# A fused attention and gated feed-forward layer: waits at four stage turns split by bank, and the last two loads of Wd multiplied token tile by token tile

**Profiler page.** How to read it: one execution, slowest core, us unless ns; L and a number is a source line. 1 busy time by engine, 2 the same in 40 slices (tenths; PEclk the granted TensorE clock), 3 DMA queues, 4 the chain that set the end, 5 groups by cost and what they waited for, 6 DMA issues and landing times.

```text
span 2617.8 us, 39235 instructions; the slowest of 8 cores (2607.7 to 2617.8 us)
## 1 busy us (share of the span) xinstructions
PE 2546.4 (97%) x14368; PEld 1284.9 (49%) x14368; DVE 1284.6 (49%) x2114; ACT 1203.3 (46%) x1127; POOL 373.3 (14%) x451
## 2 busy tenths in 40 slices
PE   5979999999999999999999999999999999999998
PEld 2534455555555555555555444444444444444443
DVE  3355355655555555556666423667667660101011
ACT  4657344444444444557776401544545443323231
POOL 0000000000000000000000000554554551000000
PEclk9989999999999999999999999999999999999999
DMA  8553613223331325522432567656565568867581
GB/s 202 164 142 129 170 58 89 85 66 86 90 89 29 101 65 121 149 76 54 94 82 53 131 109 153 109 87 111 101 117 109 103 115 211 180 139 153 97 177 41
DMA packets 114379, 290.46 MB, mean 111 GB/s; under 512 B 10896, under 2 KB 52368, under 8 KB 109584
## 3 DMA queue, kind: packets, MB, share of 16 engines
q0 software_dynamic: 38000, 163.60, 34.0%
q1 hardware_dynamic: 72736, 99.18, 12.0%
q10 hardware_dynamic: 3456, 25.17, 3.0%
HBM read 358.68 MB, written 63.44 MB: 161 GB/s over the span
## 4 chain that ended last, share of the span: by engine, by line
PE 94%; DMA 2%; DVE 2%; issue 1%; ACT 1%; ACTq 0%; DVEq 0%
PE sc L537 13%; PE pa L391 12%; PE sc L613 10%; PE pa L387 9%; PE pa L481 5%; PE pa L496 5%; PE pav L418 5%; PE pa L537 5%; PE sc L411 5%; PE pav L461 4%; PE pa L613 4%; PE sc L391 3%; PE sc L387 3%; PE sc L515 3%; PE pav L537 3%; PE pav L613 2%
## 5 line engine op out<-in xcount | busy, mean ns | idle before, releaser
L1018 ACT ACTIVATE AR<-AR 128x2048 f16<-128x2048 bf16 (+1 forms) x192 | 360.4, 1908 | 293.0 <-DMA AR<-wd 202.4
L1011 ACT COPY AR<-pav 128x1024 bf16<-128x1024 bf16 x190 | 192.5, 1013 | 440.4 <-PE pav L418 440.4
L391 PE MATMUL pa<-AR 128*128 128x512 bf16 x1536 | 366.3, 379 | 0.9 <-ACT AR L944 0.9
L537 PE MATMUL sc<-AR 128*128 128x512 f16 x1552 | 341.3, 379 | 1.2 <-DVE AR L859 1.2
L723 DVE CUSTOM_DVE_ANT_0 sc<-sc,MASK 128x1920 f32<-128x1920 f32 x128 | 277.2, 2165 | 131.0 <-PE sc L411 129.3
L613 PE MATMUL sc<-AR 128*128 128x512 bf16 x1280 | 286.7, 379 | 0.0
L387 PE MATMUL pa<-AR 128*128 128x512 bf16 x1152 | 274.5, 379 | 0.0
L1002 ACT ACTIVATE AR<-sc,smx 128x2176 bf16<-128x2176 f32 x128 | 266.3, 2080 | 8.3 <-DVE smx L726 7.9
L537 PEld LDWEIGHTS sc<-AR 128*128 128x128 f16 x1552 | 151.7, 98 | 184.7 <-issue 1.7
L905 DVE TENSOR_TENSOR AR<-AR,SIL 128x512 f32<-128x512 f32 x32 | 22.0, 687 | 400.6 <-ACT SIL L1091 400.6
L391 PEld LDWEIGHTS pa<-AR 128*128 128x128 bf16 x1536 | 139.9, 98 | 137.5 <-issue 1.4
(11 more groups left out here) (120 smaller groups left out, 2947.6 us busy)
## 6 DMA issues: line engine op xcount, KB each, us to landing
AR<-wg POOLq DMA_DIRECT2D x64, 512.0 KB, 5.2
AR<-wu POOLq DMA_DIRECT2D x64, 512.0 KB, 6.0
AR<-wd POOLq DMA_DIRECT2D x64, 512.0 KB, 7.5
AR<-x_tm ACTq DMA_DIRECT2D x16, 1024.0 KB, 6.1
d_v<-AR SPq DMA_DIRECT2D x24, 512.0 KB, 3.0
d_k<-AR SPq DMA_DIRECT2D x24, 512.0 KB, 6.3
AR<-d_k POOLq DMA_DIRECT2D x16, 768.0 KB, 5.9
AR<-d_v POOLq DMA_DIRECT2D x16, 768.0 KB, 7.4
```

The costliest lines, as they stand in the source:

```text
L391: mm = e.matmul(bank, AR[:, w0:w0 + 128], tokens(0, b if kind == "k" else 4 + b, k), start=(k == 0), stop=(k == DC - 1))
L537: mm = e.matmul(BANK[m % 8], f16(w0 + k * 128, 128), a[:, k], start=(k == 0), stop=(k == 7))
L1018: e.sign(out, AR[:, w0:w0 + 2048]).then_inc(s_sign, 1)
```

**Old kernel.**

- time, median of 3 runs: 2619.02 us (2619.01 to 2620.36)
- the profiled execution: its own time, and the span of its slowest core (core 5): 2619.31 us, 2617.8 us
- spans of cores 0 to 7: 2609.4, 2613.6, 2616.8, 2613.2, 2610.2, 2617.8, 2607.7, 2612.6 us
- busy share of the span: TensorE, VectorE, ScalarE, GpSimd: 97%, 49%, 46%, 14%
- the chain that ended last, by engine: PE 94%, DMA 2%, DVE 2%, issue 1%, ACT 1%
- granted TensorE clock, mean of core 5: 0.993
- granted TensorE clock of core 5, 1135 to 1137, 1140 to 1142 and 1145 to 1150 us: 1.00, 0.50, 1.00

**Reference program.**

```python
def reference(x, Wq, Wk, Wv, Wo, W_g, W_u, W_d):      # x: 2 x 4096 x 2048, f32
    xn = _layernorm(x)
    # attention: 16 heads of 128, causal, window of 2048 keys
    q, k, v = (heads(xn @ W) for W in (Wq, Wk, Wv))
    scores = jnp.where(mask, -jnp.inf, einsum('bqhd,bkhd->bhqk', q, k))
    attn = softmax(scores / sqrt(128))
    s = einsum('bhqk,bkhd->bqhd', attn, v).reshape(b, n, 2048) @ Wo
    # feed-forward, 8192 wide, ternary weights
    xq = activation_quant(rms_norm(xn))
    p = silu(xq @ sign(W_g).T) * (xq @ sign(W_u).T)
    g = silu(p @ sign(W_d).T)
    return x + s * g
```

**Modification.** Five places on TensorE change. At the first projection unit behind normalization the wait for all 56 evictions goes, and the first scores wait bank by bank instead. The first gate product waits for all evictions of projections but the last, and the first up product, which writes the other bank, waits for the last. The product with Wo starts without the wait for the last hidden half; its tiles 6 and 7 wait for the two readers of their banks. The first eight products of the pairs wait each for the eviction of their own bank. In the last column block of the product with Wd, the loads 14 and 15 are multiplied for token tile 0, then for token tile 1, and so on. The number of matmuls is the same.

```diff
@@ -120,6 +120,9 @@
         steps.append(("unit", u))
     return steps[:-1]
 
+
+
+LASTC = 14
 
 
 PARTS = [(0, 8), (8, 16), (16, 17)]
@@ -375,7 +378,6 @@
                     if 4 <= m and u < UNIT0:
                         e.wait_ge(s_ev0, m - 3)
                     elif UNIT0 <= u < UNIT0 + 2:
-                        e.wait_ge(s_ev0, UNIT0)
                         e.wait_ge(s_tqe, CT - OT0)
                     elif u >= UNIT0:
                         e.wait_ge(s_ev, u - UNIT0 - 1)
@@ -398,9 +400,6 @@
                 h, t = divmod(j, 8)
                 if j > 0:
                     e.wait_ge(s_exp, j)
-                else:
-                    e.wait_ge(s_ev0, UNIT0)
-                    e.wait_ge(s_tne, 2 * CT)
                 if t == 0:
                     e.wait_ge(s_kl[h % 2], 16 * (h // 2 + 1))
                     e.wait_ge(s_ql[h % 2], 16 * (h // 2 + 1))
@@ -408,6 +407,12 @@
                 for b in range(5):
                     c0 = kh_col(h % 2) + t * 128 + b * 512
                     n = 512 if b < 4 else 128
+                    if j == 0:
+
+                        if b < 4:
+                            e.wait_ge(s_ev0, UNIT0 - 3 + b)
+                        else:
+                            e.wait_ge(s_tne, 2 * CT)
                     mm = e.matmul(SC[:, b * 512:b * 512 + n], AR[:, q0:q0 + 128], AR[:, c0:c0 + n],
                                   start=True, stop=True)
                 mm.then_inc(s_s, 1)
@@ -474,7 +479,8 @@
                     if n > 0:
                         e.wait_ge(s_gs, n)
                     else:
-                        e.wait_ge(s_ev, NUNIT - UNIT0)
+
+                        e.wait_ge(s_ev, NUNIT - UNIT0 - 1)
                         e.wait_ge(s_xqt, 16 * 8)
                 for k in range(k0, k1):
                     w0 = ws_col(ld % 8) + k * 128
@@ -491,6 +497,8 @@
                         e.wait_ge(s_sign, signs_through(ld))
                     if n > 0:
                         e.wait_ge(s_gate, n)
+                    else:
+                        e.wait_ge(s_ev, NUNIT - UNIT0)
                 for k in range(k0, k1):
                     w0 = ws_col(ld % 8) + k * 128
                     mm = e.matmul(BANK[7], f16(w0, 128), tokens(0, qb, k).bitcast(F16),
@@ -501,7 +509,6 @@
             def output_projection():
                 e.wait_ge(s_ctx, 16)
                 e.wait_ge(s_cx, 64)
-                e.wait_ge(s_gate, 2 * OP)
                 for mb in range(4):
                     for c in range(4):
                         n = NWO + 4 * mb + c
@@ -510,6 +517,10 @@
                         for qt in range(8):
                             if c == 0 and mb > 0:
                                 e.wait_ge(s_oe, 8 * (mb - 1) + qt + 1)
+                            elif c == 0 and qt == 6:
+                                e.wait_ge(s_gs, 2 * OP)
+                            elif c == 0 and qt == 7:
+                                e.wait_ge(s_gate, 2 * OP)
                             for i in range(4):
                                 c0 = CTX + (4 * c + i) * 1024 + qt * 128
                                 mm = e.matmul(BANK[qt], AR[:, c0:c0 + 128], AR[:, w0 + i * 512:w0 + (i + 1) * 512],
@@ -533,13 +544,14 @@
                 m = product(name, q) - 1
                 if m >= 8:
                     bank_read(m - 8)
+                else:
+                    e.wait_ge(s_oe, 24 + m + 1)
                 for k in range(8):
                     mm = e.matmul(BANK[m % 8], f16(w0 + k * 128, 128), a[:, k], start=(k == 0), stop=(k == 7))
                 mm.then_inc(s_p, 1)
 
             def pairs():
 
-                e.wait_ge(s_oe, 32)
                 e.wait_ge(s_sa, 4)
                 for q in range(NP):
                     for i, m in enumerate("gu"):
@@ -594,28 +606,35 @@
             pairs()
 
 
+            def down(mb, c, qt):
+                w0 = ws_col((ND + mb * 16 + c) % 8)
+                if c == 0 and mb == 0:
+                    bank_read(14 * NP - 1 - (14 * NP - 1 - qt) % 8)
+                elif c == 0:
+                    e.wait_ge(s_sl, 8 * (mb - 1) + qt + 1)
+                for i in range(4):
+                    q0 = h_col(4 * c + i) + qt * 128
+                    mm = e.matmul(BANK[qt], AR[:, q0:q0 + 128], AR[:, w0 + i * 512:w0 + (i + 1) * 512],
+                                  start=(c == 0 and i == 0), stop=(c == 15 and i == 3))
+                if c == 15:
+                    mm.then_inc(s_y, 1)
+                elif qt == 7:
+                    mm.then_inc(s_wd, 1)
+
             for mb in range(4):
-                for c in range(16):
-                    n = ND + mb * 16 + c
-                    w0 = ws_col(n % 8)
-                    e.wait_ge(s_sign, signs_through(n))
+                for c in range(16 if mb < 3 else LASTC):
+                    e.wait_ge(s_sign, signs_through(ND + mb * 16 + c))
                     if mb == 0 and c == 5:
                         e.wait_ge(s_h, 4 * NP)
                     if mb == 0 and c >= 7:
                         e.wait_ge(s_hl[c - 7], 16)
                     for qt in range(8):
-                        if c == 0 and mb == 0:
-                            bank_read(14 * NP - 1 - (14 * NP - 1 - qt) % 8)
-                        elif c == 0:
-                            e.wait_ge(s_sl, 8 * (mb - 1) + qt + 1)
-                        for i in range(4):
-                            q0 = h_col(4 * c + i) + qt * 128
-                            mm = e.matmul(BANK[qt], AR[:, q0:q0 + 128], AR[:, w0 + i * 512:w0 + (i + 1) * 512],
-                                          start=(c == 0 and i == 0), stop=(c == 15 and i == 3))
-                        if c == 15:
-                            mm.then_inc(s_y, 1)
-                        elif qt == 7:
-                            mm.then_inc(s_wd, 1)
+                        down(mb, c, qt)
+
+            e.wait_ge(s_sign, signs_through(ND + 63))
+            for qt in range(8):
+                for c in range(LASTC, 16):
+                    down(3, c, qt)
 
         @block.vector
         def _(e):
```

**After the run.** Change in run time: -0.41%.

The changed kernel takes 2608.36 us (median of 6 runs, 2606.99 to 2610.68) where the kernel before takes 2619.02 (6 runs, 2618.18 to 2620.36): a ratio of 0.9959, 95% interval 0.9949 to 0.997. The forecast was 2609.2 us, range 2606.5 to 2612.5.

The account below looks back on a forecast made before the run. TensorE, busy 97% of the span, was taken to carry the chain. Savings of 5.3 + 0.6 + 3.7 = 9.6 us gave 2609.4 us, stated as 2609.2, range 2606.5 to 2612.5 us.

Parts of the forecast that it names:

- The waits at the turns: Four TensorE stage turns: waits of 0.9, 2.1, 1.1 and 1.2 us all go, 5.3 us, plus 0.6 us of overlap.
- Nothing given back: Softmax chain behind the first scores: starts as much earlier as they do, so its wait stays and gives nothing back.
- The tail: Behind the last matmul: tiles 1.73 us apart leave VectorE no queue, 6.25 us becomes 2.55, saving 3.7 us.
- The clock: Core 5 after the longest wait: clock fell to 0.50, some 1.5 us may come back, little of it counted.
- The way to the other side: Last two loads: new order halves the clock for their 13.8 us, giving 2623 us; called unlikely, chance of slower 0.01.

**Why the prediction was right.**

The kernel went from 2619.02 to 2608.36 us, by 10.7 us, where 9.6 were forecast. The main cause is that 5.9 us of idle time and handover at four stage turns of TensorE went away and that 3.7 us of VectorE's queue behind the last matmul did; these are the two mechanisms of the forecast, at the forecast sizes. What goes beyond them is about 1.6 us of low clock, which went with one of the turns and of which the forecast counted little.

- **The waits at the turns (forecast 5.3 us, and 0.6 us because an unbroken stream overlaps the modelled end of one matmul with the next start): right.** On the profiled cores the stretches ahead of the gate, of the product with Wo and of the pairs became 2.3, 1.1 and 1.4 us shorter (848.54 to 846.28, 382.8 to 381.7 without the clock's fall, 111.9 to 110.5 us), and the first turn's wait of 0.9 us is gone, with 0.16 us of overlap in its place. With the turns changed alone the three stretches were as short.
- **Nothing given back: right.** The forecast had no later stage taking the time back. The pairs and the product with Wd took the same 531.8 to 532.0 and 441.6 to 441.8 us in both kernels. The second scores still wait 1.1 us for the first exponentials, because that chain begins with the first scores and moved with them, as forecast.
- **The tail (forecast 3.7 us): right, and its mechanism is shown.** From the start of the last matmul to that of the last addition it was 5.9 us and is 2.2; the new order alone gave the same. A tile takes VectorE two operations of 0.69 us, 1.4 us in all, and tiles came 0.86 us apart. With the old order and one operation per tile the 5.9 us became 1.5: it was VectorE's rate, and not the SiLU's two buffers or TensorE. The Trainium skill, page "VectorE: DVE Perf Modes", section "The TRN2 errata — SBUF-src ops pay a fixed extra latency per instruction", gives (N+151)/0.96 ns for an f32 tensor_tensor addition, 691 ns for N = 512. The trace agrees for the addition, with a median of 692 ns; the product, also a tensor_tensor of 512, took 684.
- **The clock (forecast: 1.5 us on one core that may come back, little of it counted): the term was set too low.** The forecast took core 5 for the only core with the fall. In the kernel before, two of eight cores, core 3 and the slowest, core 5, ran at a granted clock of 0.50 (the 1.2 GHz level) behind the 2.1 us idle ahead of the first gate product, and took about 1.6 us longer. With that wait put back into the changed kernel all eight cores did; over all profiles 13 of 24 cores with the wait and none of 24 without it. The wait's price is therefore 2.3 us and, on a core that falls, about 1.6 us more. In the two profiled executions the slowest cores differ by 2617.8 - 2606.9 = 10.9 us: 0.9 up to the first scores, 2.3 at the gate, 2.6 from the gate to the product with Wo (1.1 of it the wait there, the rest the clock), 1.4 at the pairs, 3.7 at the tail. That the 0.9 comes out as the first turn's wait is partly chance, since the cores reach their first scores 8 to 9 us apart; and which cores fall differs from one profile to the next (3 and 5 before, 1, 2 and 4 with the last loads alone), so that the core that came last was one of them is in part chance too. The Trainium skill, page "TensorE: Matmul & The Clock Gate", section "Wait — 56ns, not 53.3ns?", gives a start-to-start time of 426.7 ns at 1.2 GHz and 215.7 ns at 2.4 GHz for N = 512. The trace agrees: eight gate matmuls without the fall take 1.89 us in records of 0.38, that is 0.216 us from start to start, and in the fall matmuls start 0.43 us apart.
- **The way to the other side (the clock falls to half during the last two loads, 2623 us) did not come about.** From the start of the product with Wd to its last matmul all kernels took 441.6 to 441.8 us, with either order.
- **What no term covers.** The cores reach their first scores at 282 to 290 us in the kernel before and at 281 to 289 in the changed one, and the time is that of the last core. Each gain here is smaller than that spread, so single times (2609.4 and 2611.6 us for the turns alone, 2613.7 to 2616.0 for the last loads alone) show them less well than the stretches of the traces. From the first scores to the end, by the median of the cores without the clock's fall, it is 2326.3 us before, 2321.2 with the turns alone, 2322.4 with the last loads alone and 2317.6 with both: 5.1 and 3.9 us apart, 8.7 together, so the two parts add up to within 0.3 us.

**What to carry to other kernels.**

Where one engine is busy 97% of the time, list its few remaining waits with their releasers: a wait that names more than the next instruction needs (all banks instead of its own) can be moved to the instruction that needs it, and such gains add up if the trace shows the later stages unchanged. Behind the last matmul, compare the rate at which results come with the rate of the engine that finishes them; when they come faster (0.86 us against 1.4), spread them by doing the last piece of the sum result by result, if its operands are there in time (here the product with Wd took no longer for it). A wait of 2 us may cost more than itself (here up to 1.6 us more), so look at the granted clock behind it.

**What was not expected of the hardware.**

The fall of the clock behind the same 2.1 us of idle time ahead of the first gate product is not regular: it came on 5 of 16 cores with all the old turns, on 8 of 8 with only the gate's wait put back. Why it comes on some cores and not on others stays open.

Once, on one of the 32 cores profiled with the new first turn, the first scores met another wait in place of the one removed, that for the load of the queries (core 2 of the kernel with the turns changed and the last loads in the old order, waits of TensorE behind 275 us):

```profile
PE sc L416 <- DMA AR<-d_q: 1.3, 1, 1.3
```

Its 1.3 us are more than the 0.9 us of the wait removed there, and this core was the slowest of its execution (2610.1 us). Why the load came late there is not shown.
